# The cross attentions of a two-layer decoder: every engine's order set anew

## The chip, the cores and the metric

The kernel runs on one core of one Trainium2 chip. Times are device microseconds of one execution. The median of three runs of the kernel before is 3571.76 us (3571.15 to 3585.74).

## What is computed

Two decoder layers over 64 sequences of 128 tokens, width 128, fp32. Each layer adds to `x` a self attention, a cross attention on a context of 120 tokens, and a feed-forward part with experts. The change concerns the two cross attentions, `c0` in layer 0 and `c1` in layer 1. Cut to what matters (`c1` differs in its scale, `sqrt(8)`, and in a `log(key_abundance)` added to the scores):

```python
def _L0_xattn_ref(q, k, v, Wq, bq, Wk, bk, Wv, bv, Wo, bo):   # q = layernorm(x); k = v = ctx
    qh = (q @ Wq.T + bq).reshape(B, Sq, HEADS, HEAD_SIZE)     # 16 heads of 8
    kh = (k @ Wk.T + bk).reshape(B, Sk, HEADS, HEAD_SIZE)
    vh = (v @ Wv.T + bv).reshape(B, Sk, HEADS, HEAD_SIZE)
    scores = jnp.einsum('bqhe,bkhe->bhqk', qh, kh) / jnp.sqrt(jnp.float32(E))
    probs = jax.nn.softmax(scores, axis=-1)
    attn = jnp.einsum('bhqk,bkhd->bqhd', probs, vh)
    return attn.reshape(B, Sq, E) @ Wo.T + bo
x = x + _L0_attn_ref(_layernorm(x), ...)            # a0, linear
x = x + _L0_xattn_ref(_layernorm(x), ctx_1024, ctx_1024, ...)   # c0
x = x + _L0_ffn_ref(_layernorm(x), ...)             # f0
x = x + _L1_attn_ref(_layernorm(x), ...)            # a1
x = x + _L1_xattn_ref(_layernorm(x), ctx_1024, ctx_1024, fside_BxS2_0, ...)   # c1
x = x + _L1_ffn_ref(_layernorm(x), ...)             # f1
```

## The kernel before

`x` stays in SBUF through all six phases, which run one after the other with a barrier between them: `a0`, `c0`, `f0`, `a1`, `c1`, `f1`. One function, `attention_phase`, writes the four attentions; `kind` is "linear" (`a0`), "cross" (`c0`), "scrambled" (`a1`) or "weighted" (`c1`), and `cross` is true for `c0` and `c1`.

An attention works through 32 steps of G = 2 sequences. A step `t` passes through four stages in four successive steps of the loop, so that in loop step `t` every engine works on `t`, B = t-1, C = t-2 and D = t-3:

- `t`: the inputs `xn` are transposed (PE `transpose_inputs`, L732; ACT copies them to `lnT`, L451). PE projects queries, keys (L739, L743) and values (L754). ACT writes the fp32r "high part" of queries and keys (`high_parts`, L419), DVE the remainder, the "low part" (`low_parts`, L565). DVE takes the values (L581), POOL spreads them into `v_ext` (L363, L367).
- placing by DMA: SP's queue copies the maxima (`place_maxima`, L265), the high queries (`place_q`, L276, eight transfers), the next context (`load_ctx`, L248), and `q_hi` and `k_blocks` for the scores (`place_for_maxima`, L292 and L295, five transfers). POOL's queue copies the keys (`stacks_k_stack`, L335, three transfers) and the low queries (L350, four transfers), each after the last score product of the step two back.
- B: eight score products (`scores`, L775) into two banks, each followed by a row maximum on DVE (`maximum`, L607). PE transposes the maxima (`transpose_maxima`, L725), ACT copies them to `negmaxT` (`take_maxima`, L425), and SP writes them as row 96 of `q_blocks`.
- C: eight transposed score products less the maximum (`scores_transposed`, L788) into two banks, an exponential on ACT (L457) for each, and eight groups of value products (`values`, L800) into one bank, which ACT copies out after each half (`take_out`, L390).
- D: for each of the two sequences, over one bank `post`: PE transposes the output (`transpose_out`, L705), DVE takes reciprocal and product (`normalise_out`, L506 and L509), PE transposes (`transpose_attended`, L710), DVE copies (`take_attended`, L515), PE projects (`project_out`, L714), DVE adds to `x` (`add_y`, L520).
- for the step to come, DVE and ACT make the layernorm: `stats_of` (L482, L486), `rstd_of` (L378, L381), `normalise` (L494).

The order on each engine is written out by hand. `step(t)` runs through ten slots, and each operation names its slot and its distance in steps. What sets the pace between engines are semaphores alone: every engine executes its list in order, so that a wait holds all that stands behind it on that engine. Two PSUM banks, `misc`, serve the small products of a step in turn: `uses` lists them in order, a use takes bank `pos[name] % 2`, and `take_bank` waits until the last user of that bank has been read. `run_steps` emits the first five steps as straight code, then a loop of two steps per turn, then the rest as straight code.

In `c0` and `c1` the ten slots give this order on each engine (in brackets the distance to `t`; the number behind a name is that of the product of the step, or of the sequence):

```
PE   scores0(-1) xnT values5(-3) scores1 values6 attT0(-3) scores2 scoresT0(-2) values7(-3) y0(-3)
     scores3 scoresT1 q,k scores4 scoresT2 values0(-2) outT1(-3) scores5 scoresT3 values1 v scores6
     scoresT4 values2 attT1(-3) scores7 scoresT5 values3 y1(-3) scoresT6 maxT(-1) scoresT7 outT0(-2) values4
ACT  lnT exp0(-2) exp1 high take1(-3) exp2 exp3 exp4 rstd(+1) exp5 exp6 take0(-2) maxT(-1) exp7
DVE  max0(-1) out0(-3) max1 attT0(-3) max2 max3 y0(-3) low max4 max5 out1(-3) stats(+1) max6
     attT1(-3) v max7 norm(+1) y1(-3)
SP   maxima(-2) high queries(-1) context(+1) q_hi and k_blocks(0)
POOL bias(0) keys(0) low queries(0) v_ext(0)
```

## Time and profile before

| | us |
|---|---|
| median of three runs | 3571.76 |
| profiled execution | 3575.9 |
| its span, first to last instruction | 3574.2 |
| mean granted TensorE clock | 0.886 of full speed |

Busy time of the profiled execution, as a share of its span:

```profile
PE 2929.1 (82%) x21120; PEld 1693.2 (47%) x21120; DVE 2177.0 (61%) x5591; ACT 1712.9 (48%) x3446; POOL 973.9 (27%) x1634
```

PE is TensorE's products, PEld its weight loads, which run beside them. The shares are means over six phases with different limits. `c0` takes about 530 to 1000 us of the span, `c1` about 2450 to 2930. To see what sets the pace of a phase, the reader has to take its own stretch: how long a step takes there (the distance from one step's transfer of the maxima to the next step's), how busy PE is, and what PE waited for.

### The profile page before, as it was taken

To read this page: it belongs to the slowest core of one execution; us is meant where nothing else is said; L and a number is where in the kernel's file an instruction comes from. 1 tells how busy PE (TensorE), PEld (TensorE's weight loads), DVE (VectorE), ACT (ScalarE), POOL (GpSimd) and SP (SyncE) were. 2 spreads that over 40 slices of the span, in tenths; PEclk is the share of its full clock that TensorE was granted. 3 is DMA by queue.
4 is the path that set the end of the run, shared out by engine and by line. 5 is a ranking of instruction groups with operands and counts; after the bars stand their busy time and mean duration, and the time that the engine had idled before them with its cause. 6 is when DMAs were issued, how large, how long until landed. Compare 5 with 4: busy or idle time off the path is not lost. (4 is left out here: it accounts for less than half of the span.)

```text
span 3574.2 us, 72183 instructions
## 1 busy us (share of the span) xinstructions
PE 2929.1 (82%) x21120; PEld 1693.2 (47%) x21120; DVE 2177.0 (61%) x5591; ACT 1712.9 (48%) x3446; POOL 973.9 (27%) x1634
## 2 busy tenths in 40 slices
PE   4777767888849999999668887876888859999997
PEld 2444434454422222222134444443555538888887
DVE  5666665666646666666445555554666646666664
ACT  2222224455538888888534444443555533333332
POOL 4333323333300000000165656552434410000000
PEclk9888888999969999999877878776999969999999
DMA  4333323333336656666254445442434420000001
GB/s 90 50 53 53 53 43 82 85 83 84 80 72 124 120 117 118 117 117 118 54 63 59 63 61 62 59 62 51 88 86 87 88 60 1 1 0 0 0 0 48
DMA packets 240153, 236.93 MB, mean 66 GB/s; under 512 B 154190, under 2 KB 208976, under 8 KB 235700
## 3 DMA queue, kind: packets, MB, share of 16 engines
q1 hardware_dynamic: 197555, 169.75, 25.5%
q0 software_dynamic: 42496, 65.92, 10.8%
q8 instruction: 52, 0.85, 0.1%
q14 instruction: 50, 0.40, 0.0%
HBM read 84.65 MB, written 8.39 MB: 26 GB/s over the span
## 5 line engine op out<-in xcount | busy, mean ns | idle before, releaser
L1030 ACT ACTIVATE f_act_out<-f_hid 128x512 f32<-128x512 f32 x1024 | 529.0, 612 | 129.1 <-PE f_hid L1208 128.1
L607 DVE TENSOR_REDUCE c_negmax<-c_bank 128x4 f32<-128x480 f32 x512 | 332.7, 650 | 268.6 <-PE c_bank L775 268.2
L457 ACT ACTIVATE c_probs<-c_bank 120x512 f32<-120x512 f32 x512 | 305.3, 596 | 338.0 <-PE c_bank L788 336.4
L1414 ACT ACTIVATE f_silu<-f_bank 128x512 f32<-128x512 f32 x256 | 151.6, 598 | 351.8 <-PE f_bank L1541 351.6
L607 DVE TENSOR_REDUCE a_negmax<-a_bank 128x4 f32<-128x512 f32 x256 | 175.5, 686 | 228.8 <-PE a_bank L775 224.9
L1084 DVE SCALAR_TENSOR_TENSOR f_prod<-f_exp,f_b,f_spread 128x512 f32<-128x512 f32 x256 | 188.9, 750 | 201.5 <-PE f_exp L1216 184.7
L800 PE MATMUL a_bank<-a_probs,a_v_ext 128*32 128x128 f32 x4096 | 257.0, 340 | 64.7 <-ACT a_outT L390 56.2
L1216 PE MATMUL f_exp<-f_act_out,f_w 128*32 128x512 f32 x2048 | 291.5, 643 | 1.2 <-DVE f_prod L1084 1.1
L788 PE MATMUL a_bank<-stacks_q_blocks,stacks_k_stack 96*128 96x512 f32 (+1 forms) x512 | 270.6, 531 | 20.6 <-issue 9.8
L1208 PE MATMUL f_hid<-f_h_stack,f_w 50*128 50x512 f32 x1024 | 240.6, 503 | 55.3 <-ACT f_act_out L1030 54.8
L775 PE MATMUL c_bank<-stacks_k_blocks,stacks_q_hi 128*128 128x480 f32 x512 | 254.1, 498 | 21.3 <-DMA stacks_k_blocks<-c_k_parts 19.9
L457 ACT ACTIVATE a_probs<-a_bank 128x512 f32<-128x512 f32 x256 | 154.1, 602 | 241.0 <-PE a_bank L788 239.7
L800 PE MATMUL c_bank<-c_probs,c_v_ext 120*32 120x128 f32 x4096 | 222.3, 292 | 46.2 <-ACT c_outT L390 39.6
L1208 PEld LDWEIGHTS f_hid<-f_h_stack,f_w 50*128 50x128 f32 x1024 | 94.2, 193 | 341.4 <-ACT f_act_out L1030 310.0
L1511 DVE TENSOR_TENSOR f_h<-f_bank,f_silu 128x512 f32<-128x512 f32 x256 | 174.1, 689 | 130.5 <-ACT f_silu L1414 72.2
L1548 PEld LDWEIGHTS f_bank<-f_wd,f_h 128*128 128x128 f32 x2048 | 248.0, 191 | 9.9
L1548 PE MATMUL f_bank<-f_wd,f_h 128*128 128x128 f32 x2048 | 248.8, 275 | 0.0
L788 PE MATMUL c_bank<-stacks_q_blocks,stacks_k_stack 97*120 97x512 f32 x512 | 223.9, 440 | 19.3 <-DMA stacks_q_blocks<-c_negmaxT 18.4
L335 POOL DMA_DIRECT2D stacks_k_stack<-c_k_parts x192 | 108.9, 571 | 479.8 <-PE c_bank L788 450.9
L775 PE MATMUL a_bank<-stacks_k_blocks,stacks_q_hi 128*128 128x512 f32 x256 | 173.6, 679 | 68.3 <-DMA stacks_k_blocks<-a_k_parts 61.3
L339 POOL DMA_DIRECT2D a_k_placed<-a_k_parts x256 | 157.5, 622 | 259.2 <-DVE a_k_parts L565 259.2
L1539 PE MATMUL f_bank<-f_x_hi,f_w_hi 128*128 128x512 f32 x512 | 212.5, 415 | 0.0
(229 smaller groups left out, 5747.5 us busy)
## 6 DMA issues: line engine op xcount, KB each, us to landing
f_spread<-f_scratch SPq DMA_DIRECT2D x256, 256.0 KB, 8.4
stacks_k_stack<-c_k_parts POOLq DMA_DIRECT2D x192, 120.0 KB, 3.2
stacks_q_blocks<-a_q_parts SPq DMA_DIRECT2D x512, 32.0 KB
stacks_q_blocks<-c_q_parts SPq DMA_DIRECT2D x512, 32.0 KB
stacks_k_stack<-a_k_parts POOLq DMA_DIRECT2D x96, 128.0 KB, 4.2
f_h_stack<-f_h_parts SPq DMA_DIRECT2D x96, 128.0 KB, 13.8
stacks_q_blocks<-a_q_parts POOLq DMA_DIRECT2D x256, 32.0 KB, 4.5
stacks_q_hi<-c_q_parts SPq DMA_DIRECT2D x64, 128.0 KB
```

Of the source, the lines that this page charges most:

```text
L457: act.activation(probs[:keys, n, :], scoreT_ps[n % 2][:keys, :], ACT.Exp, scale=scale).then_inc(probs_ready, 1)
L607: dve.tensor_reduce(out=negmax[:, B.ring, :].rearrange("p (j q) -> p j q", j=4)[:, :, g * G + b], in_=score_ps[n % 2][:, 0:4 * keys].rearr ...
L775: pe.matmul(score_ps[n % 2][:, 0:4 * keys], head(q_hi[B.ring][:], g, b, SEQ), heads4(k_blocks[B.ring][:], g, b, keys), start=True, stop=Tr ...
L788: pe.matmul(scoreT_ps[n % 2][:keys, :], head(k_stack[C.ring][0:rows], g, b, keys), heads4(q_blocks[C.ring][0:rows], g, b, SEQ), start=True ...
L800: pe.matmul(out_ps[32 * j:32 * j + 32, g * SEQ:(g + 1) * SEQ], v_ext[:keys, s.ring, b, 4 * g + j, :], probs[:keys, n, j * SEQ:(j + 1) * SE ...
L1030: act.activation(act_out[:, k % 16, :], hid_ps[:, k % HID_BANKS, :], ACT.Gelu).then_inc(act_ready, 1)
L1084: dve.scalar_tensor_tensor(out=prod[:, u % 4, g, :], in0=exp_ps[:, g, :], scalar=b2[:, half:half + 1], in1=spread[s.ring][:, 4 * jj + 2 * ...
L1208: pe.matmul(hid_ps[:, (2 * n + g) % HID_BANKS, :], w1[at:at + ROWS, 128 * c:128 * c + 128], h_stack[s.ring][at:at + ROWS, row, :], start=T ...
L1216: pe.matmul(exp_ps[32 * i:32 * i + 32, g, :], w2[:, 4 * half + i, :], act_out[:, (8 * u + 2 * i + g) % 16, :], start=True, stop=True, tile ...
L1511: dve.tensor_tensor(h[:, n % 4, :], u_ps[n % 2][:], silu[:, n % 2, :], ALU.mult).then_inc(h_ready, 1)
L1539: pe.matmul(ps[:], w_hi[:, col:col + 128], x_h, start=True, stop=False)
L1548: last = pe.matmul(y_ps[e % 2][:, b * EMB:(b + 1) * EMB], h[:, 2 * (e % 2) + c, b * SEQ:(b + 1) * SEQ], wd[:, e, c, :], start=(c == 0), st ...
```

## The change

The slots become twentieths of the old ones (`SLOTS = 200`), every operation gets a due time in a table `AT` (its quotient by 200 is the distance in steps, its remainder the slot), and `due` decides whether an operation stands at a slot. The prologue begins at step -3, so that the layernorm of step 0 comes out of the table, and the loop makes one turn less, with two more steps as straight code. `turns_of_bank` names the users of each of the two shared banks instead of counting them off; in all four attentions each use keeps the bank and the predecessor that it had. For `a0` and `a1` the table gives the same order on every engine as before. For `c0` and `c1` it gives this:

```
PE   scores0(-1) values5(-3) scores1 values6 attT0(-3) q,k scores2 scoresT0(-2) values7(-3) scores3
     scoresT1 y0(-3) scores4 scoresT2 values0(-2) outT1(-3) scores5 scoresT3 values1 scores6 scoresT4
     values2 v scores7 scoresT5 values3 scoresT6 attT1(-3) maxT(-1) y1(-3) scoresT7 values4 outT0(-2) xnT(+1)
ACT  lnT high exp0(-2) take1(-3) exp1 exp2 exp3 exp4 exp5 maxT(-1) take0(-2) exp6 rstd(+2) exp7
DVE  max0(-1) max1 attT0(-3) max2 max3 y0(-3) max4 low max5 max6 out1(-3) max7 attT1(-3) y1(-3)
     stats(+2) v out0(-2) norm(+2)
SP   maxima(-2) high queries(-1) q_hi and k_blocks(0) context(+1)
POOL v_ext(-1) low queries(0) bias(0) keys(0)
```

The same instructions and transfers are executed, each as often as before. The diff, cut: left out are the helpers that only gather lines which stood in `step` before, the same replacement of `pos[...] % 2` by `bank_of[...]` at every use, and DVE's `step`, which is rewritten like ACT's and PE's.

```diff
@@ -90,15 +90,14 @@
     q_blocks, k_stack, q_hi, k_blocks = stacks["q_blocks"], stacks["k_stack"], stacks["q_hi"], stacks["k_blocks"]
     steps_n = BATCH // G
 
-    uses = [("xnT", 0), ("q", 0), ("k", 0), ("v", 0)]
     if cross:
-        uses = [("unused", 0)] + uses
-    if scrambled:
-        uses += [("vback", 1)]
-    if not linear:
-        uses += [("maxT", 1)]
-    pos = {name: n for n, (name, _) in enumerate(uses)}
-    n_max, n_sp, n_pool, n_shift = (4, 8, 4, 4) if scrambled else (5, 8, 7, 1)
+        turns_of_bank = [[("q", 0), ("v", 0)], [("xnT", 0), ("k", 0), ("maxT", 1)]]
+    elif scrambled:
+        turns_of_bank = [[("xnT", 0), ("k", 0), ("vback", 1)], [("q", 0), ("v", 0), ("maxT", 1)]]
+    else:
+        turns_of_bank = [[("xnT", 0), ("k", 0)], [("q", 0), ("v", 0)]]
+    bank_of = {name: n for n, turns in enumerate(turns_of_bank) for name, _ in turns}
+    n_max, n_sp, n_pool, n_shift = (4, 8, 4, 4) if scrambled else (5, 8, 7, 1) if linear else (5, 8, 7, 1)
...
-        SLOTS = 10
-
-        AT = {"act_high": 3, "act_rstd": 6, "dve_low": 3, "dve_stats": 5, "dve_v": 6, "dve_norm": 7}
+        SLOTS = 200
+
+        if cross:
+            AT = {"pe_scores": 203, "pe_scoresT": 444, "pe_xnT": -8, "pe_outT0": 589, "pe_values": [485, 505, 525, 545, 585, 605, 625, 645], 
+                "pe_attT0": 628, "pe_y0": 671, "pe_qk": 40, "pe_outT1": 690, "pe_v": 142, "pe_attT1": 766, "pe_y1": 781, "pe_maxT": 367, 
+                "act_exp": 440, "act_high": 2, "act_take1": 646, "act_rstd": -235, "act_take0": 544, "act_maxT": 343, "act_lnT": 1, 
+                "dve_max": 200, "dve_out0": 570, "dve_attT0": 623, "dve_y0": 665, "dve_low": 88, "dve_out1": 724, "dve_attT1": 741, 
+                "dve_stats": -233, "dve_v": 169, "dve_norm": -218, "dve_y1": 746}
+        else:
+            AT = {"pe_scores": 200, "pe_scoresT": 441, "pe_xnT": 2, "pe_outT0": 583, "pe_values": [484, 504, 524, 544, 584, 604, 624, 644], 
+                "pe_attT0": 625, "pe_y0": 646, "pe_qk": 67, "pe_outT1": 688, "pe_v": 109, "pe_attT1": 730, "pe_y1": 751, "pe_vback": 372, 
+                "pe_maxT": 373, "act_lnT": 0, "act_exp": 441, "act_features": 62, "act_high": 63, "act_take1": 664, "act_rstd": -75, 
+                "act_take0": 566, "act_maxT": 367, "act_group": 188, "dve_max": 200, "dve_mask": 441, "dve_out0": 602, "dve_attT0": 623, 
+                "dve_y0": 664, "dve_features": 65, "dve_low": 66, "dve_out1": 707, "dve_attT1": 728, "dve_stats": -90, "dve_v": 131, 
+                "dve_group_v": 332, "dve_norm": -47, "dve_group_k": 354, "dve_vback": 395, "dve_y1": 776}
         if linear:
-            AT.update({"act_high": 4, "dve_low": 5})
-
-        def values_slot(n):
-
-            return n + 4 if n < 4 else n + 5
+            AT.update({"act_high": 83, "dve_low": 109})
 
         def live(s):
             return not s.static or 0 <= s.off < steps_n
 
+        def due(t, slot, at):
+
+            s = t.back(at // SLOTS)
+            return s if at % SLOTS == slot and live(s) else None
+
+        def starts(t):
+            return t.static and t.off == 0
...
-            loops = (steps_n - lead) // 2
-            for t in range(lead):
+            loops = (steps_n - lead - 2) // 2
+            for t in range(-3, lead):
                 body(Step(0, t))
             with eng.Fori(0, loops) as i:
                 for u in range(2):
                     body(Step(i, lead + u))
-            for t in range(lead + 2 * loops, steps_n + 3):
+            for t in range(lead + 2 * loops, steps_n + 5):
                 body(Step(0, t))
...
-                if cross:
-                    load_ctx(Step(0, 0))
...
-                    if not linear and live(t.back(2)):
-                        place_maxima(t.back(2))
-                    if live(t.back(1)):
-                        place_q(t.back(1))
-                    if cross and live(t.back(-1)):
-                        load_ctx(t.back(-1))
-                    if not linear and live(t):
-                        place_for_maxima(t)
+                    if cross:
+                        if live(t.back(2)):
+                            place_maxima(t.back(2))
+                        if live(t.back(1)):
+                            place_q(t.back(1))
+                        if live(t):
+                            place_for_maxima(t)
+                        if live(t.back(-1)):
+                            load_ctx(t.back(-1))
...
+                def add_bias(s):
+                    pool.wait_ge(xn_done, s.count(1, 1))
+                    pool.tensor_tensor(x_sb[:, s.ds(G), :], x_sb[:, s.ds(G), :],
                                        bo[:].unsqueeze(1).broadcast_to([128, G, EMB]), ALU.add).then_inc(x_biased, 1)
 
+                def place_keys(s):
...
+                def place_low_queries(s):
+                    r = s.ring
+                    need(pool, scoresT_mm, s.back(1).count(8, 0))
+                    pool.wait_ge(qlo_ready, s.count(1, 1))
                     pass_waits(pool)
                     for j in range(4):
                         pool.dma_start(raw_words(q_blocks[r][64 + 8 * j:72 + 8 * j, j, :]), rows_of(q_parts, r, 1, j)).then_inc(stack_low[r], 16)
-                    if not scrambled:
...
+                def extend_values(s):
+                    r = s.ring
+                    pool.wait_ge(vraw_ready, s.count(1, 1))
+                    need(pool, values_mm, s.back(1).count(32, 0))
+                    pass_waits(pool)
...
+
+                def step(t):
+                    if cross:
+                        if live(t.back(1)):
+                            extend_values(t.back(1))
+                        if live(t):
+                            place_low_queries(t)
+                        if live(t):
+                            add_bias(t)
+                        if live(t):
+                            place_keys(t)
+                    elif live(t):
+                        add_bias(t)
+                        place_keys(t)
+                        if scrambled:
+                            place_values(t)
+                        place_low_queries(t)
+                        if linear:
+                            extend_values(t)
...
                     for slot in range(SLOTS):
-                        n = slot - 2
-                        if not linear and live(C) and n >= 0:
-                            act.wait_ge(scoresT_mm, C.count(8, n + 1))
-                            need(act, values_mm, C.count(32, 4 * n - 28))
-                            act.activation(probs[:keys, n, :], scoreT_ps[n % 2][:keys, :], ACT.Exp, scale=scale).then_inc(probs_ready, 1)
-                        if slot == 3 and linear and live(t):
-                            features(t)
-                        if slot == AT["act_high"] and live(t):
-                            high_parts(t)
...
+                        if s := due(t, slot, AT["act_lnT"]):
+                            take_inputs(s)
+                        for n in range(8):
+                            s = due(t, slot, AT["act_exp"] + 20 * n)
+                            if s and not linear:
+                                exponentials(s, n)
+                        if linear and (s := due(t, slot, AT["act_features"])):
+                            features(s)
+                        if s := due(t, slot, AT["act_high"]):
+                            high_parts(s)
+                        if s := due(t, slot, AT["act_take1"]):
+                            take_out(s, 1)
+                        if s := due(t, slot, AT["act_rstd"]):
+                            rstd_of(s)
+                        if s := due(t, slot, AT["act_take0"]):
+                            take_out(s, 0)
+                        s = due(t, slot, AT["act_maxT"])
+                        if s and not linear:
+                            take_maxima(s)
+                        if scrambled and (s := due(t, slot, AT["act_group"])):
+                            group_q(s)
 
...
-                def transpose_maxima(B, t):
-                    take_bank("maxT", t)
+                def transpose_maxima(B):
+                    take_bank("maxT", B)
...
+                                values(s, n)
+                        if s := due(t, slot, AT["pe_xnT"]):
+                            transpose_inputs(s)
+                        if s := due(t, slot, AT["pe_outT0"]):
+                            transpose_out(s, 0)
+                        if s := due(t, slot, AT["pe_attT0"]):
+                            transpose_attended(s, 0)
+                        if s := due(t, slot, AT["pe_y0"]):
+                            project_out(s, 0)
+                        if s := due(t, slot, AT["pe_qk"]):
+                            project_qk(s)
+                        if s := due(t, slot, AT["pe_outT1"]):
+                            transpose_out(s, 1)
+                        if s := due(t, slot, AT["pe_v"]):
+                            project_v(s)
+                        if s := due(t, slot, AT["pe_attT1"]):
+                            transpose_attended(s, 1)
+                        if s := due(t, slot, AT["pe_y1"]):
+                            project_out(s, 1)
+                        if scrambled and (s := due(t, slot, AT["pe_vback"])):
+                            transpose_values(s)
+                        s = due(t, slot, AT["pe_maxT"])
+                        if s and not linear:
+                            transpose_maxima(s)
```

## Rows read from the trace of the kernel before

**Rows 1.** Engines by stretch: stretch, its us, busy us, PEclk, DMA share, GB/s:
```profile
580.00:1000.00 420.00, 358.24 (x3141) 206.10 (x3145) 255.79 (x719) 214.85 (x471) 147.04 (x289) 0.97 0.36 79
2480.00:2880.00 400.00, 350.99 (x3135) 203.50 (x3136) 263.50 (x740) 216.18 (x477) 162.22 (x325) 0.99 0.40 86
3000.00:3200.00 200.00, 200.00 (x1250) 177.94 (x1249) 136.69 (x425) 74.25 (x126) 6.41 (x5) 1.00 0.00 1
```

**Rows 2.** Waits of PE in `c1`, 2507 to 2864: us, times, longest:
```profile
PE c_bank L800 <- ACT c_outT L390: 20.4, 26, 0.8
PE c_bank L705 <- ACT c_outT L390: 19.2, 26, 0.8
PE c_bank L788 <- DMA stacks_q_blocks<-c_negmaxT: 0.3, 1, 0.3
```

**Rows 3.** Waits of PE in `c0`, 602 to 864:
```profile
PE c_bank L788 <- DMA stacks_q_blocks<-c_negmaxT: 8.3, 9, 1.2
```

**Rows 4.** Timeline of SP's queue: start, length, instruction; second and 31st issue of `c0`, of `c1`:
```profile
567.67 0.56 SPq L265 DMA_DIRECT2D stacks_q_blocks<-c_negmaxT  x1
...
971.65 0.56 SPq L265 DMA_DIRECT2D stacks_q_blocks<-c_negmaxT  x1
...
2493.04 0.56 SPq L265 DMA_DIRECT2D stacks_q_blocks<-c_negmaxT  x1
...
2877.53 0.56 SPq L265 DMA_DIRECT2D stacks_q_blocks<-c_negmaxT  x1
```

**Rows 5.** Timeline of one `c1` step: start, length, engine, instruction, [idle before <-releaser]:
```profile
2734.48 0.33 PE L710 MATMUL c_bank<-const_ident,c_attended 128*128 128x128 f32 x1
...
2734.90 0.28 DVE L515 COPY c_attendedT<-c_bank 128x128 f32<-128x128 f32 x1
...
2737.48 0.39 PE L788 MATMUL c_bank<-stacks_q_blocks,stacks_k_stack 97*120 97x512 f32 x1
...
2738.66 0.43 PE L800 MATMUL c_bank<-c_probs,c_v_ext 120*32 120x128 f32 x8 [0.79 <-ACT c_outT L390]
...
2739.73 0.39 PE L788 MATMUL c_bank<-stacks_q_blocks,stacks_k_stack 97*120 97x512 f32 x1
...
2740.05 0.43 PE L800 MATMUL c_bank<-c_probs,c_v_ext 120*32 120x128 f32 x8
...
2743.55 0.28 PE L725 MATMUL c_bank<-const_ident,c_negmax 128*32 128x128 f32 x1
...
2743.64 0.49 PE L788 MATMUL c_bank<-stacks_q_blocks,stacks_k_stack 97*120 97x512 f32 x1
...
2744.88 0.66 PE L705 MATMUL c_bank<-const_ident,c_outT 128*128 128x128 f32 x4 [0.75 <-ACT c_outT L390]
...
2745.82 0.48 PE L775 MATMUL c_bank<-stacks_k_blocks,stacks_q_hi 128*128 128x480 f32 x1
```

**Rows 6.** The same timeline: the maxima's copy on ACT, then POOL's and SP's queues:
```profile
2731.45 0.25 ACT L425 ACTIVATE c_negmaxT<-c_bank 32x128 fp32r<-32x128 f32 x1
...
2731.56 1.71 POOL L335 DMA_DIRECT2D stacks_k_stack<-c_k_parts  x3 [7.14 <-PE c_bank L788]
...
2731.95 0.56 SPq L265 DMA_DIRECT2D stacks_q_blocks<-c_negmaxT  x1
...
2738.83 0.40 SPq L248 DMA_DIRECT2D c_ctxT<-in_ctx  x1
...
2740.15 2.86 SPq L295 DMA_DIRECT2D stacks_k_blocks<-c_k_parts  x4
```

**Rows 7.** DMA issues with us to landing, `c0`, 654 to 667 and 668 to 681:
```profile
stacks_q_blocks<-c_negmaxT SPq DMA_DIRECT2D x1, 16.0 KB, 4.0
...
stacks_q_blocks<-c_negmaxT SPq DMA_DIRECT2D x1, 16.0 KB, 2.9
```

**Rows 8.** Timeline of the fill of `c0`:
```profile
535.87 2.85 SPq L295 DMA_DIRECT2D stacks_k_blocks<-c_k_parts  x4
...
543.52 0.77 PE L775 MATMUL c_bank<-stacks_k_blocks,stacks_q_hi 128*128 128x480 f32 x1 [6.60 <-DMA stacks_k_blocks<-c_k_parts]
```

327 lines of the change are left out of this document (153 added, 174 removed).

## Prediction

> **What bounds the kernel now.** I read the engines by stretch first. In `c0` PE is busy 358 of 420 us, in `c1` 351 of 400, while DVE, ACT and POOL stay at 66% or less [rows 1]. PE is the engine to follow, and it still loses 12 to 15%. Next the pace: 29 steps lie between the second and the 31st issue of the maxima, 403.98 us in `c0` and 384.49 us in `c1`, so 13.93 and 13.26 us a step [rows 4]. Then PE's waits. In `c1` two waits of some 0.75 us stand in every step, both for ACT's copy of the outputs (`c_outT`), and hardly one for a DMA [rows 2]. `c0` has a third, for the transfer of the maxima into `q_blocks`: 8.3 us in 262 us, which is 0.44 us a step [rows 3]. `a0` and `a1` keep their order on every engine, `f0` and `f1` are not touched. So the whole effect has to come out of 32 steps in `c0` and 32 in `c1`.
>
> **The two waits for ACT.** In the old order values0 stands behind scoresT2, and ACT works through exp1 and two high parts before it copies the second half out. From scoresT2 to values0 pass 1.18 us (2737.48 to 2738.66); scoresT3 to values1, the same pair without a wait, takes 0.32 [rows 5]. The loss is 0.86 us. From scoresT7 to outT0 pass 1.24 us (2743.64 to 2744.88) [rows 5], and against the same 0.32 the loss is 0.92. The new ACT order puts take1 right behind exp0, and the high parts ahead of it, where they wait only for q and k, which PE now makes a score product earlier. It puts take0 before exp6 instead of behind it, and PE puts maxT, y1, scoresT7 and values4 ahead of outT0. Between values7 and values0 PE has five products to do, in which ACT needs one exponential and the copy. Both waits should go: 13.26 - 0.86 - 0.92 = 11.48 us in `c1`.
>
> **A new wait.** attT1, maxT and y1 now stand together on PE. y1 needs DVE's copy of what attT1 made. In the old order attT0 begins at 2734.48 and the copy ends at 2735.18, 0.70 us later [rows 5]. The maxima's transpose, all that lies between, occupies PE for 0.09 us (2743.55 to 2743.64) [rows 5], and attT1 itself about as much. What is left is about 0.55 us a step, lost anew. I take 11.48 + 0.55 = 12.05, and give back 0.25, an estimate, for small waits of the old step that are covered now: attT0 stood right behind DVE's out0, which DVE now makes before the step ends. That is 11.8 us by PE's own list. Its bounds: nothing of the small waits comes back and ACT's copy is late by another 0.2 (12.25), or y1's wait is hidden behind a late maximum that PE would have waited for anyway (11.3).
>
> **SP's queue.** Its order gains in one place: `q_hi` and `k_blocks` go ahead of the context. From the maxima's issue (2731.95) to the end of the last `k_blocks` issue (2743.01) pass 11.06 us [rows 6]; the queue is nearly full, and it can't turn in less. Without the context and its gap (0.65, from 2738.83 to the next issue, an estimate by its 0.40 and a gap like that before the maxima) 10.41 us lie before the end of `k_blocks`. It then has to land. The landing takes at most 2.81 us, since scores0 starts at 2745.82 [rows 5] without a wait for it, and at least about 2.34, the 2.9 of the maxima less their 0.56 of issuing [rows 6, 7]. In the new order a step's maxima reach SP some 0.78 us after their transpose began (0.28 transpose, 0.25 copy, 0.25 until the issue) [rows 5, 6]. PE comes from that transpose to scores0 in 2.27 us before (2743.55 to 2745.82), of which 0.92 was the lost wait [rows 5]; with the new wait and with y1 and xnT in between, at 0.28 each as the transpose, it is 2.27 - 0.92 + 0.55 + 0.56 = 2.46. So the loop through SP asks for a step of 10.41 + 2.34 to 2.81 + 0.78 - 2.46 = 11.1 to 11.5 us. That is below 11.8, with 0.3 us to spare. It is the next bound.
>
> **POOL's queue.** The step's `v_ext` goes first, with the one of the step before, and waits for values7, whose consumer stands a whole step later. Low queries now go before the bias and the keys. So the keys' three transfers of 120 KB start not 0.39 us before the maxima [rows 6] but after four small transfers and the bias, an estimated 3 us later. In `c0` the maxima took 4.0 us to land in one step and 2.9 in the next [rows 7], and only the steps of the first kind have the wait. I take the 0.44 us of [rows 3] as gone. Bounds: all of it, or none, 29 x 0.44 = 13 us. The Trainium skill ("DMA: Bandwidth & Descriptors", section "Queues, rings and completion order") says that each DMA engine takes its queues in turn, a packet of each. By that rule neighbouring key transfers delay the maxima wherever both are issued together, and moving them away ends it, as I take it. The trace agrees only in part: in `c1` the same two lie 0.39 us apart and PE waits 0.3 us in 357. If the distance in fact does nothing, the forecast is 13 us higher, about 3488.
>
> **DVE and ACT.** DVE ends its step with out0, which waits for PE's outT0, and norm(+2), which waits for rstd, which waits for stats behind y1; max0 stands behind them. ACT's exp7 and lnT stand behind rstd. Nothing of this is new work, and norm has a step of lead, but the row of handovers is as long as PE's list from y1 to q,k. I cost it at nothing because PE has eleven products there (an estimated 3.5 us, at 0.32 each), and keep up to 0.8 us a step for it in a rival. The bank table, the helpers and the straight code of two more steps I cost at nothing: same predecessor for each use, and both step forms run at one pace. The earlier layernorm and xnT may give 1 us in each fill, against bounds of 3 us either way.
>
> **The sum.** `c1`: 29 x (13.26 - 11.8) = 42 us. `c0`: its 13.93 hold 13.26, the 0.44, and 0.23 more. Part of that rest is clock, granted at 0.97 against 0.99 [rows 1]; I leave 0.2 in: 29 x (13.93 - 12.0) = 56 us. Fill: 1 us each, kept out. Together 98 us from the profiled execution's 3575.9, so 3478, and 4 us less to the median, since that execution stood 4.1 above the 3571.76: 3474.
>
> **The rivals.**
> First, the waits move on (0.20): the chain of handovers through DVE and ACT, or the `post` bank, holds q,k and scores2 by 0.8 us a step. `c1` runs at 12.6, `c0` at 12.8: 19 + 33 = 52 us, 3520. For it: stats, rstd, exp7, lnT and q,k stand in one row. Against it: DVE is busy 66% of `c1` [rows 1].
> Second, nothing won (0.11): y1's new wait, high parts that hold up exp0, and DVE's wait at out0 cost together what the two ACT waits cost, 1.8 us a step. Both phases stay near 13.3 and 13.9, about 3568. It also stands for the case that the new places make no other order where it matters. Against it: 0.55 is the only one of them with a row.
> Third, slower (0.07): the landing of `k_blocks` decides. In the fill the last issue ended at 538.72 and PE's scores0 could start at 543.52, 4.8 us later [rows 8], where `k_blocks` ran beside the keys. With the 1.1 us by which the maxima's landing varies [rows 7] it is 5.9 us: a step of 10.41 + 5.9 + 0.78 - 2.46 = 14.6 us, 39 us more in `c1` and 19 in `c0`, 3630. It decides from 3.1 us of landing on, where the loop reaches 11.8, and makes the kernel slower from about 4.9. Against it: 2.81 at most in the steady steps.
> A lower clock from denser work is no rival: PE busy all of 200 us is granted 1.00 [rows 1].
>
> **How the numbers follow.** The forecast, 0.62, is 3474, with its own range of 3440 (11.3 us in `c1` and 11.5 in `c0`, 57 + 70 us, and the fills) to 3513 (12.25 us, and the wait for the maxima stays in `c0`: 12.9 there; 29 + 30 us). For 8 in 10 most of the first rival comes in: 3440 to 3535. A measurement of this kernel tells 0.5% (18 us) from no change. Faster: 0.62 + 0.20 = 0.82; within 0.5%: 0.11; slower: 0.07.
>
> **What would show it.** The distance of the maxima's issues falls to about 11.8 in `c1` and 12.0 in `c0`; PE's waits for `c_outT` vanish; a wait of y1 (L714's line) for `c_attendedT` of about 0.5 appears; the `c0` wait for `c_negmaxT` goes; SP has hardly a pause left. Wrong would be: waits for `k_blocks` at scores0 (third rival), for `c_lnT` at q,k or for `c_negmax` at scores2 (first), or other phases that change by more than 3 us.

## The result, and the profile after

| us | before | after |
|---|---|---|
| median | 3572.83 (3571.15 to 3585.74) | 3425.21 (3421.81 to 3430.58) |
| ratio after to before | | 0.9581 [0.9555, 0.9606] |
| profiled execution, its span | 3575.9, 3574.2 | 3421.8, 3420.1 |
| mean granted clock | 0.886 | 0.893 |

The change takes 147.6 us off. The forecast was 98 us off, 3474 us, in a range of 3440 to 3535. The direction came out, and the steps did; the size did not, and the time lies below the range.

The engine line of the page after. PE has the 21120 products of before, and a few points more of the span, since the span is shorter:

```profile
PE 2891.2 (85%) x21120; PEld 1677.8 (49%) x21120; DVE 2191.2 (64%) x5591; ACT 1714.5 (50%) x3446; POOL 976.8 (29%) x1634
```

**Where the time went.** I cut each cross attention at three marks: its first weights transfer on SP, the second and the 31st issue of the maxima, and the first transfer of the phase behind it (for `c1` the second, 0.4 us behind the first, in every kernel alike). This gives a fill, 29 steps and a drain. After, by stretch (us of the stretch, then busy us and instructions of PE, PEld, DVE, ACT, POOL, then PEclk, DMA share, GB/s), first `c0`, then `c1`:

```profile
526.40:560.80 34.40, 21.75 (x88) 13.07 (x88) 18.91 (x53) 11.31 (x27) 12.12 (x22) 0.61 0.34 90
560.80:901.30 340.50, 331.36 (x3045) 194.77 (x3045) 262.24 (x715) 210.91 (x464) 147.69 (x290) 1.00 0.52 99
901.30:928.30 27.00, 22.15 (x228) 12.06 (x227) 11.86 (x34) 12.63 (x25) 5.10 (x11) 0.94 0.13 30
2362.70:2396.80 34.10, 21.61 (x96) 13.33 (x96) 19.33 (x53) 11.82 (x28) 13.00 (x25) 0.61 0.35 90
2396.80:2738.10 341.30, 331.46 (x3043) 194.55 (x3036) 261.81 (x713) 209.72 (x462) 160.50 (x319) 1.00 0.52 99
2738.10:2766.60 28.50, 22.82 (x230) 12.43 (x230) 12.25 (x36) 13.26 (x26) 5.63 (x12) 0.91 0.14 30
```

The kernel before, in the same form:

```profile
525.40:567.70 42.30, 21.55 (x90) 13.20 (x91) 18.63 (x49) 12.36 (x29) 13.25 (x24) 0.65 0.35 76
567.70:971.65 403.95, 346.21 (x3047) 199.96 (x3046) 255.21 (x719) 209.60 (x463) 147.68 (x291) 0.98 0.38 83
971.65:1007.30 35.65, 26.49 (x227) 14.29 (x225) 11.40 (x32) 12.13 (x23) 4.07 (x9) 0.78 0.12 23
2450.90:2493.00 42.10, 21.37 (x90) 13.10 (x91) 18.45 (x49) 12.28 (x29) 13.95 (x26) 0.61 0.39 77
2493.00:2877.50 384.50, 338.18 (x3047) 195.94 (x3047) 254.97 (x719) 209.23 (x463) 158.99 (x320) 1.00 0.41 87
2877.50:2920.40 42.90, 33.05 (x227) 17.42 (x225) 11.83 (x34) 12.43 (x24) 4.62 (x11) 0.60 0.10 20
```

| | `c0` before | after | gain | forecast | `c1` before | after | gain | forecast |
|---|---|---|---|---|---|---|---|---|
| fill | 42.3 | 34.4 | 7.9 | kept out | 42.1 | 34.1 | 8.0 | kept out |
| 29 steps | 404.0 | 340.5 | 63.5 | 56 | 384.5 | 341.3 | 43.2 | 42 |
| one step | 13.93 | 11.74 | | 12.0 | 13.26 | 11.77 | | 11.8 |
| drain | 35.6 | 27.0 | 8.6 | none | 42.9 | 28.5 | 14.4 | none |

From the first weights transfer to the next phase's, `c0` went from 481.9 to 401.9 us and `c1` from 469.5 to 403.9, together 145.6 us; the other 8.5 of the 154.1 between the profiled executions lie outside, nearly all in `a1` (678.4 to 670.5 us), whose instructions stand in the same order in both. Over the runs below, `a1` took 670.5 to 681.4 us without an edit to it, so I put those 8 down to no cause. The prediction named other phases that change by more than 3 us as a sign of being wrong; `a1` varies by more than that from build to build, so this sign could not tell.

What the steps were forecast to show is there, except for the wait of `c0`'s scores. Waits of PE after, `c1` 2450 to 2720 (us, times, longest), which answers to [rows 2]; `c0` has the same two lines, 5.8 and 0.6 us in 248 us, and no line for the maxima, against [rows 3]:

```profile
PE c_bank L773 <- DVE c_attendedT L575: 6.3, 23, 0.3
PE c_bank L834 <- DMA stacks_k_blocks<-c_k_parts: 1.0, 3, 0.6
```

Of the waits for `c_outT` one of 0.5 us is left in each phase's 29 steps. One step of `c1` on the timeline, to be held against [rows 5] and [rows 6] (start, length, engine, instruction, [idle before <-releaser]):

```profile
2620.64 0.27 PE L769 MATMUL c_bank<-const_ident,c_attended 128*128 128x128 f32 x1
...
2620.75 0.27 PE L784 MATMUL c_bank<-const_ident,c_negmax 128*32 128x128 f32 x1
2620.95 0.29 DVE L575 COPY c_attendedT<-c_bank 128x128 f32<-128x128 f32 x1 [0.47 <-PE c_bank L769]
2621.14 0.27 ACT L479 ACTIVATE c_negmaxT<-c_bank 32x128 fp32r<-32x128 f32 x1 [0.40 <-PE c_bank L784]
...
2621.30 0.49 PE L773 MATMUL c_bank<-c_wo,c_attendedT 128*128 128x128 f32 x2 [0.28 <-DVE c_attendedT L575]
2621.31 0.59 ACT L444 ACTIVATE c_outT<-c_bank 128x512 f32<-128x512 f32 x1
...
2621.57 0.56 SPq L277 DMA_DIRECT2D stacks_q_blocks<-c_negmaxT  x1
...
2621.96 0.42 PE L859 MATMUL c_bank<-c_probs,c_v_ext 120*32 120x128 f32 x8
...
2622.38 0.63 PE L764 MATMUL c_bank<-const_ident,c_outT 128*128 128x128 f32 x4
...
2622.98 0.46 PE L834 MATMUL c_bank<-stacks_k_blocks,stacks_q_hi 128*128 128x480 f32 x1
...
2628.96 2.85 SPq L307 DMA_DIRECT2D stacks_k_blocks<-c_k_parts  x4
```

attT1, maxT and y1 (L769, L784, L773) stand together, and y1 starts 0.66 us after attT1. take0 (ACT L444) starts at 2621.31, and values4 (L859) at 2621.96, 0.06 us after take0 ended and with no idle time shown: that looks like cover and is not, as e9 and e11 show. From the maxima's issue to the end of the last `k_blocks` issue, 10.24 us pass (2621.57 to 2631.81).

SP's waits for the maxima's copy, 590 to 860, before and after, say how long that queue stands empty. 45.3 us have become 6.6, about 0.3 us a step:

```profile
SPq L219 <- ACT c_negmaxT L425: 45.3, 19, 4.3
```

```profile
SPq L234 <- ACT c_negmaxT L479: 6.6, 12, 0.7
```

### The profile page after: what moved, and what is told of

It reads as the page before. It is cut to its first block and busy times, and to the rows that moved or that the text cites. A ratio compares the mean times of both kernels' runs of the same rounds, so it can differ in the third digit from the quotient of the medians.

```text
span 3420.1 us, 71841 instructions
## 1 busy us (share of the span) xinstructions
PE 2891.2 (85%) x21120; PEld 1677.8 (49%) x21120; DVE 2191.2 (64%) x5591; ACT 1714.5 (50%) x3446; POOL 976.8 (29%) x1634
## 5 line engine op out<-in xcount | busy, mean ns | idle before, releaser
L859 PE MATMUL a_bank<-a_probs,a_v_ext 128*32 128x128 f32 x4096 | 257.8, 341 | 66.3 <-ACT a_outT L444 53.7
L376 POOL DMA_DIRECT2D stacks_q_blocks<-c_q_parts x256 | 141.8, 560 | 416.3 <-PE c_bank L847 383.6
L859 PE MATMUL c_bank<-c_probs,c_v_ext 120*32 120x128 f32 x4096 | 217.2, 285 | 1.1 <-ACT c_outT L444 1.1
L847 PE MATMUL c_bank<-stacks_q_blocks,stacks_k_stack 97*120 97x512 f32 x512 | 214.5, 419 | 0.8 <-DMA stacks_q_blocks<-c_negmaxT 0.8
L859 PEld LDWEIGHTS a_bank<-a_probs,a_v_ext 128*32 128x32 f32 x4096 | 97.1, 124 | 240.5 <-issue 148.1
```

What stands on the lines that cost most here:

```text
L847: pe.matmul(scoreT_ps[n % 2][:keys, :], head(k_stack[C.ring][0:rows], g, b, keys), heads4(q_blocks[C.ring][0:rows], g, b, SEQ), start=True ...
L859: pe.matmul(out_ps[32 * j:32 * j + 32, g * SEQ:(g + 1) * SEQ], v_ext[:keys, s.ring, b, 4 * g + j, :], probs[:keys, n, j * SEQ:(j + 1) * SE ...
```

## Experiments

Each kernel was timed beside the kernel before on its chip; ratios are to that. Diffs are against the kernel of the change, except where "before" is said. All phase lengths are cut as above.

### Which of the parts does it: the table, the queues, or the way the code is laid out

**e1** keeps the new layout of the code (prologue from -3, one loop turn less, the named banks) and goes back to the old places and both old queues.

```diff
-        if cross:
+        if False:
             AT = {"pe_scores": 203, ...
...
-                        if live(t):
-                            place_for_maxima(t)
                         if live(t.back(-1)):
                             load_ctx(t.back(-1))
+                        if live(t):
+                            place_for_maxima(t)
...
-                        if live(t.back(1)):
-                            extend_values(t.back(1))
-                        if live(t):
-                            place_low_queries(t)
                         if live(t):
                             add_bias(t)
-                        if live(t):
                             place_keys(t)
+                            place_low_queries(t)
+                            extend_values(t)
```

> The changed kernel with only its emission kept (prologue from step -3, one loop turn less, two more straight steps, table and due): the cross attentions get the old order on PE, ACT, DVE, SP and POOL. In the change the fill and drain of c0 and c1 together lost 39 us where 2 were forecast. Theory A (the new order does that too): this kernel stands at the kernel before, 3573 +- 5, steps of 13.9 and 13.3 us, fill of c0 42 us, drains 36 and 43 us. Rival B (the emission does it: the earlier layernorm, the straight code at the end): fills and drains lose most of the 39 us here, 3535 to 3545, at unchanged steps.

Measured 3558.92 us, ratio 0.9945 [0.9928, 0.9963]. `c1` 13.38 us a step, as before; `c0` 13.36, where before has 13.93. The small gain is all in `c0`'s steps. The fills are 42.0 and 42.6. The drains were 41.7 and 35.1 us, at granted clocks of 0.65 and 0.88, where before has 35.7 and 42.9: no gain there.

**e2** has the old places with the new SP and POOL orders (the first hunk of e1 alone); **e3** the new places with the old SP and POOL orders (the other two hunks).

> As the first, but SP's and POOL's queues in the new order, and PE, ACT and DVE in the old. Theory A (SP and POOL carry only the third wait of c0): the c0 wait for the maxima's transfer goes, 13 us; c1 stays at 13.3 a step; about 3560. Rival B (the fill was held by k_blocks landing beside the keys, 4.8 us after its issue): besides that each fill loses 5 to 8 us, about 3545. Rival C (the key transfers' distance does nothing): 3573.

> The changed kernel with SP's and POOL's queues in the old order, PE, ACT and DVE in the new one. Theory A (the table is worth the two ACT waits, the queues the rest): c1 at 11.8 to 12.0 a step, c0 about 0.4 slower, 3440 to 3450. Rival B (SP's queue decides: with the context ahead of q_hi and k_blocks these land 0.65 us later than scores0 comes): both phases at 12.2 to 12.4 a step, waits for k_blocks in front of scores0, about 3455 to 3465.

e2: 3536.35 us, 0.9892 [0.9865, 0.9919]; steps 13.22 and 13.21, fills 37.9 and 38.2, drains 36.4 and 37.0. e3: 3481.54 us, 0.9741 [0.9714, 0.9768]; steps 12.50 and 12.18, fills 37.5 and 36.5, drains 26.8 and 28.2.

So the drains' gain comes with the new places alone, and so does most of the steps'. The queues are worth 2.4 to 4.4 us of each fill (e2 against e1, the change against e3), the places some 4 and 6 (e3 against e1). But e3 is 56 us slower than the change by the medians, 47 by the profiled executions, and 34 of these lie in the steps. PE waits there for `k_blocks`, 15.5 and 12.5 us in the 29 steps of `c0` and `c1`, where the change has 0.6 and 1.9. Waits of PE in e3, `c0`, 602 to 900:

```profile
PE c_bank L831 <- DMA stacks_k_blocks<-c_k_parts: 14.4, 14, 1.6
```

### The two queues one by one

**e5** puts back POOL's order alone, **e6** SP's alone (third and second hunk of e1).

> The changed kernel with POOL's queue alone in the old order (bias, keys, low queries, values), SP's in the new. The run with both queues old stood at 12.5 and 12.2 us a step with 28 us of waits for k_blocks, and fills of 37 instead of 34 us. Theory A (SP's order is what the steps need, POOL's only the fill): steps within 0.1 us of the change (11.75), fills 37 us, 3430 to 3436. Rival B (the key transfers beside the other DMAs slow SP's landings): waits for k_blocks come back in part, steps of 12.0 or more, 3440 to 3455.

> The changed kernel with SP's queue alone in the old order (the context ahead of q_hi and k_blocks). Theory A (SP's queue is the next bound, with next to nothing to spare): the 0.65 us by which k_blocks is later shows in full as waits for k_blocks, steps of 12.2 to 12.4, 3455 to 3465. Rival B (0.3 us are to spare, as the prediction had it): 0.35 us a step, 11.9 to 12.1, 3440 to 3448. Rival C (POOL's order was the reason): steps as in the change.

e5: 3430.58 us, 0.9599 [0.9581, 0.9617]; steps 11.73 and 11.72, fills 37.4 and 35.7. e6: 3430.24 us, 0.9600 [0.9584, 0.9617]; steps 11.79 and 11.77, fills 34.1 both. The change itself was 0.9581, and run again 0.9596 (e16 below). Neither queue by itself is worth anything in the steps that can be measured; both together are worth 34 us there, and 56 in the median. The prices don't add up, and the timeline says why. In e3 the last `k_blocks` issue ends at 707.94, the keys are issued 1.9 us behind it, and scores0 starts 3.9 us after that end:

```profile
705.09 2.85 SPq L307 DMA_DIRECT2D stacks_k_blocks<-c_k_parts  x4
...
709.85 1.70 POOL L356 DMA_DIRECT2D stacks_k_stack<-c_k_parts  x3 [6.33 <-PE c_bank L844]
...
711.83 0.48 PE L831 MATMUL c_bank<-stacks_k_blocks,stacks_q_hi 128*128 128x480 f32 x1 [1.45 <-DMA stacks_k_blocks<-c_k_parts]
```

In e6 SP is as late, but POOL's keys come after scores0, which starts 2.36 us after the last issue ended (710.49) and waits for nothing:

```profile
707.64 2.85 SPq L307 DMA_DIRECT2D stacks_k_blocks<-c_k_parts  x4
...
712.85 0.46 PE L834 MATMUL c_bank<-stacks_k_blocks,stacks_q_hi 128*128 128x480 f32 x1
...
715.55 1.70 POOL L356 DMA_DIRECT2D stacks_k_stack<-c_k_parts  x3
```

In e5 the keys stand at their old place, but `k_blocks` goes ahead of the context, and its last issue ends 2.6 us before them (713.59 and 716.21); scores0 does not wait either. Of these three the landing is late only where the keys come 1.9 us behind. The Trainium skill ("DMA: Bandwidth & Descriptors", section "Queues, rings and completion order") says that each DMA engine takes its queues in turn, a packet of each. The traces of e3 and e6 agree: 3.9 us beside three transfers of 120 KB, and at most 2.36 where none is issued beside it (at most, since PE does not wait there).

### ACT's old places

**e4** puts four of ACT's operations back where they were, **e11** only take0 and maxT (behind exp6 and rstd, in that order). The diff is e4's; e11 has its last two numbers.

```diff
-                "act_high": 2, "act_take1": 646, "act_take0": 544, "act_maxT": 343,
+                "act_high": 63, "act_take1": 664, "act_take0": 566, "act_maxT": 367,
```

> The changed kernel with four operations of ACT in their old places: high parts and take1 behind exp1, take0 and maxT behind exp6. Theory A (both waits for ACT's copy of the outputs were ACT's order): they come back, 0.8 us each, less what PE now has in between (maxT, y1, scoresT7 and values4 ahead of outT0): 0.9 to 1.6 us a step, 55 to 95 us more than the change, 3480 to 3520. Rival B (PE's order alone hides them): below 0.3 us a step, under 3445. If the drain's gain came from ACT's order as well, the drains go back from 27 and 28.5 towards 36 and 43 us.

> The changed kernel with take0 and maxT of ACT alone behind exp6; high parts and take1 stay where the change put them. With all four in their old places a step took 16.1 us. values4 needs the bank that take0 empties, and PE has it ahead of outT0 now. Theory A (take0 is most of it: PE waits at values4 for exp6 and for take0, and the maxima start a microsecond later): 1 to 2 us a step more than 11.75, 3490 to 3550. Rival B (the high parts and take1 are most of it): under 0.5 us a step, under 3460.

e4: 3696.81 us, 1.0339 [1.0303, 1.0375], steps 16.10 in both phases. e11: 3599.75 us, 1.0073 [1.0048, 1.0099], steps 14.67 and 14.66. Both are slower than the kernel before, by edits that restore what the kernel before has. I had expected 55 to 95 us more than the change from e4; it is 272. In its 29 steps of `c0` PE's products also take longer, 362.7 us against 331.4, at a granted clock of 0.92. PE's waits, first e4 (600 to 980), then e11 (602 to 980):

```profile
PE c_bank L859 <- ACT c_outT L444: 81.1, 47, 2.2
```

```profile
PE c_bank L859 <- ACT c_outT L444: 54.3, 25, 2.2
```

And one such wait of e11 on the timeline: take0 now stands behind the layernorm's two operations, which wait for `stats`, which waits for y1, and values4 waits for take0:

```profile
700.41 0.30 ACT L432 ACTIVATE c_logvar<-c_mv,const_eps_ln 128x2 f32<-128x2 f32 x1 [1.55 <-DVE c_mv L546]
700.74 0.20 ACT L435 ACTIVATE c_rstd<-c_logvar 128x2 f32<-128x2 f32 x1
700.90 0.60 ACT L444 ACTIVATE c_outT<-c_bank 128x512 f32<-128x512 f32 x1
...
701.55 0.43 PE L859 MATMUL c_bank<-c_probs,c_v_ext 120*32 120x128 f32 x8 [2.18 <-ACT c_outT L444]
```

values4 goes into the one bank that take0 empties. So it waits for take0 itself and cannot be take0's cover.

### q and k, and the layernorm

**e14** puts the projections of q and k back, `pe_qk` from 40 to 67. **e7** puts back the four places of the layernorm and its transpose (`act_rstd` -75, `dve_stats` -90, `dve_norm` -47, `pe_xnT` 2).

> The changed kernel with PE's projection of queries and keys alone in its old place, behind scoresT1. Theory A (the rest of the fill's gain, 4 us a phase beyond POOL's queue, is the earlier q,k): fills go from 34 to 37 or 38 us. Rival B (it is something else): fills within 1 us of 34. In the steps ACT's high parts, now first in ACT's list, hold exp0 back until PE comes to q,k, and scoresT2 waits for exp0: over 1 us a step more, 3490 or more, if ACT's and PE's places have to fit one another as the run with take0 showed.

> The changed kernel with stats, rstd, norm and xnT in their old places (layernorm one step ahead instead of two, xnT at the start of the step that uses it). Theory A (the earlier layernorm is what shortens the fill beyond the queues' part): fills go from 34 back to 38 us, the steps hardly move, 3430 to 3437. Rival B (the new place gives DVE and ACT room in every step): steps longer by 0.2 us or more, over 3440.

e14: 3522.68 us, 0.9859 [0.9839, 0.9879]; steps 13.18 and 13.27, fills 39.5 both. e7: 3426.96 us, 0.9585 [0.9568, 0.9603]; steps 11.77 and 11.74, fills 35.2 and 34.8. The layernorm's new places are worth nothing in the steps and some 0.7 us in each fill. Without q's and k's place the steps are as long as before's in `c1`. ACT's high parts stand ahead of exp0 and hold it when q is late: in e14 ACT waits up to 3.3 us for q's product, in the change up to 1.8. Waits of PE in e14, `c0`, 602 to 900:

```profile
PE c_bank L847 <- ACT c_probs L503: 17.4, 22, 0.8
```

This is one more product that waits for ACT, 0.8 us a step. The rest of the 1.4 us by which the step is longer is PE's busy time, 349.2 us in 29 steps against 331.4.

The fills of e14 are 5 us longer than the change's, more than the 3 or 4 expected, but hardly by waits. The fill of `c0` in e14, in the form used above:

```profile
526.80:566.30 39.50, 25.68 (x88) 14.21 (x88) 19.20 (x53) 11.21 (x27) 12.10 (x22) 0.55 0.32 82
```

Of the 5.1 us by which it is longer, 3.9 are PE's busy time (25.68 us against 21.75), at a granted clock of 0.55 against 0.61, and only 1.2 are idle. Up to the first issue of the maxima both kernels take the same (23.3 and 23.4 us). From there to the second e14 takes 16.2 us at a granted clock of 0.51, the change 11.0 at 0.84. `c1` shows the same.

### What bounds the changed kernel

**e8** takes SP's queue down. It had written the high queries of `c0` and `c1` twice, to rows 0 and 32; POOL now issues the second four of the eight.

```diff
-    ... (5, 8, 7, 1) if linear else (5, 8, 7, 1)
+    ... (5, 8, 7, 1) if linear else (5, 4, 11, 1)
...
                             place_low_queries(t)
+                        if live(t):
+                            place_high_queries(t)
```

**e9** moves attT1 from behind scoresT6 to ahead of values3, so that DVE's copy is done before y1. **e10** is both.

```diff
-                "pe_attT1": 766,
+                "pe_attT1": 744,
```

> The changed kernel with four of the eight high query transfers moved from SP's queue to POOL's, behind the low queries. Theory A (SP's queue, 11.1 us full, and PE's list stand within 0.2 us of each other at 11.75): the steps fall to what PE's list needs, 11.5 to 11.65, 3412 to 3420. Rival B (PE's list alone sets the step): 11.75, 3425. Rival C (the four transfers on POOL push the keys and hold up PE two steps later): over 3430.

> The changed kernel with one operation moved: attT1 of PE goes from behind scoresT6 to ahead of values3, so that values3 and scoresT6 (0.8 us) lie between it and y1, which waited 0.28 us for DVE's copy in each step of the change. Theory A (this wait is a real loss on PE's list): the wait goes, 0.2 to 0.3 us a step, but SP's queue, 11.1 to 11.5 us long, begins to hold scores0 for k_blocks: 11.55 to 11.65 a step, 5 to 12 us less, 3414 to 3421. Rival B (y1's wait is covered by take0, for which values4 waits anyway): steps at 11.75, 3425.

> The move of attT1 and the four high query transfers on POOL together; the second alone gave 11.68 us a step. Theory A (PE's list is the bound once SP has room): 11.68 less 0.25, 11.4 to 11.5 us a step, 3400 to 3412. Rival B (y1's wait is covered by take0): 11.68, 3422.

e8: 3423.19 us, 0.9578 [0.9562, 0.9594], steps 11.68 both. e9: 3420.91 us, 0.9572 [0.9556, 0.9589], steps 11.70 and 11.62. e10: 3415.28 us, 0.9554 [0.9538, 0.9571], steps 11.51 both. SP waits 58.4 us for maxima in e8 where the change waits 6.6 (590 to 860), and the step falls by 0.06 in `c0` and 0.09 in `c1`: SP is not the bound by itself. In e9 y1's wait is gone, and values4 has it instead. With attT1 early, the room on SP is worth 0.19 and 0.11 us a step (e10 against e9), so the two bounds stood close together. Waits of PE in e9, `c0`, 602 to 850:

```profile
PE c_bank L859 <- ACT c_outT L444: 9.1, 21, 0.5
```

**e13** is e10 with ACT's take0 ahead of its copy of the maxima, `"act_take0": 544` to `542`. **e16** is the change again, on e13's chip.

> The kernel with the early attT1 and four high query transfers on POOL (11.51 us a step, PE waiting 0.42 us a step for take0 ahead of values4), and take0 put ahead of ACT's maxT. Theory A (take0's end is now what values4 waits for, and values3 is done 0.5 us before the maxima's transpose): the wait goes, 0.2 to 0.4 us a step, 11.1 to 11.3 us, 3390 to 3405. Rival B (the maxima, copied 0.4 us later, come late to the first transposed score product two steps on): waits for c_negmaxT, 11.5 or more.

> The changed kernel itself, on the chip of this call, to compare the version above with: 3425 +- 5, steps of 11.75 us, fills of 34 and drains of 27 to 28.5 us; a1, whose order never changed, anywhere between 670 and 681 us as in the runs so far.

e13: 3406.47 us (3400.64 to 3409.62), 0.9537 [0.9521, 0.9553]. e16: 3432.48 us (3421.23 to 3434.51), 0.9596 [0.9575, 0.9617]. The intervals lie apart, so e13 beats both kernels, the change by 26 us on the same chip. Its 29 steps by stretch, `c0` and `c1`:

```profile
558.80:885.40 326.60, 325.71 (x3049) 196.25 (x3045) 258.84 (x716) 209.20 (x463) 210.52 (x406) 1.00 0.56 103
2393.20:2717.90 324.70, 324.57 (x3049) 196.22 (x3045) 258.79 (x716) 208.60 (x463) 223.46 (x435) 1.00 0.55 103
```

PE is busy nearly all of both, 11.26 and 11.20 us a step: its own list is the length of the step now.

### The drain, and `c0`'s third wait

**e12** is the kernel before, in which PE makes 64 transposes more at the end of each of the two phases, 54 of them in the drain as it is cut here. They do nothing for the output: their bank is overwritten. They only keep PE at work between its waits.

```diff
+                def keep_busy(t, n):
+                    pe.wait_ge(vraw_ready, min(t.off, steps_n))
+                    for _ in range(n):
+                        pe.transpose(misc[0][:, 0:SEQ], const["ident"][:], const["ident"][:])
...
+                    ending = cross and t.static and t.off >= steps_n - 1
...
+                        if ending and slot == 2:
+                            keep_busy(t, 10)
+                        if ending and t.off >= steps_n and slot in (4, 9):
+                            keep_busy(t, 4)
```

> The kernel before, with 10 small transposes on PE ahead of the first transposed score product and 4 ahead of the outputs' waits, in the last steps of c0 and c1 only, into a bank that nobody uses there; their results are not used. In the drains of the kernel before the granted clock was 0.78 and 0.60, and PE's products took 26.5 and 33 us where those of the change take 22.5 at 0.92. Theory A (the drain's gain is half clock, half waits: PE stops for the maxima's late transfer and its clock falls): with PE kept busy the clock stays above 0.9 and the drains take 32 to 34 us instead of 36 and 43, 5 to 15 us less in all. Rival B (the clock falls for another reason, the end of the score products): drains as before or longer by the 1 to 2 us of the transposes. The steps of c0 tell besides whether their alternation of 13.45 and 14.15 us is of that kernel or of that run.

Measured 3566.28 us, 0.9978 [0.9966, 0.9990]. The drains of e12:

```profile
977.10:1011.40 34.30, 27.24 (x281) 17.55 (x279) 11.24 (x32) 12.11 (x23) 4.04 (x9) 1.00 0.13 25
2878.10:2910.90 32.80, 26.86 (x281) 17.52 (x279) 11.60 (x34) 12.37 (x24) 4.55 (x11) 0.98 0.14 26
```

With 54 products more, PE is busy 26.9 us in `c1`'s drain where before has 33.05 without them, because the clock is granted at 0.98 and not at 0.60, and the drain is 10 us shorter (42.9 to 32.8). `c0`'s, which had 0.78, gains 1.3. Together the drains of e12 take 67.1 us. With the old order and without these products they take 78.6 before, 76.8 in e1, 73.4 in e2 and 77.6 in e15; with the new order 55.5. So keeping PE at work is worth some 6 to 12 us in both drains. Of what then remains down to 27.0 and 28.5 us, idle time explains all in `c1` (4.3 us; PE is idle for 9.9 us before and 5.7 after) and in `c0` 4.3 of 7.3 us (9.2 and 4.9); for the other 3 no run gives a cause.

**e15** is the kernel before with one loop turn less: its last two looped steps are straight code.

```diff
-            loops = (steps_n - lead) // 2
+            loops = (steps_n - lead - 2) // 2
```

> The kernel before with one loop turn less and two more steps as straight code, nothing else. With the whole new emission and the old order c0 ran at 13.36 us a step, without the alternation of 13.45 and 14.15 us that the kernel before has shown in two profiles (13.93 and 14.03 on average). Theory A (the loop's length or the code's place does it): c0 at 13.3 to 13.4, 3556 to 3562. Rival B (the prologue does it, which lets the two steps of a turn fall into another rhythm): c0 at 13.9 to 14.05, 3573 +- 6.

Measured 3561.94 us, 0.9967 [0.9955, 0.9979]; steps 13.54 and 13.29. Its waits of PE in `c0`, 569 to 962, where before has 13.5 us in 14 waits over its 29 steps:

```profile
PE c_bank L788 <- DMA stacks_q_blocks<-c_negmaxT: 4.2, 5, 1.9
```

The third wait falls to a third although neither a place nor a queue moved. In e1 it is 3.7 us, in e2 1.8, in e3, where POOL's keys are where they were, there is none.

## Why the forecast was right in the steps and wrong in the sum

**The two waits for ACT.** Right. Both are gone, and 29 steps of `c1` gained 43.2 us against the 42 forecast. The agreement to 1 us is luck in part, since the terms missed in both directions. In `c1`'s 29 steps the two waits held 42.5 us of idle time, where 1.78 us a step makes 51.6; the new wait holds 7.9, where 0.55 makes 16; and PE's busy time fell by 6.7 us (338.2 to 331.5), which no term names. The 0.25 us a step given back "for small waits", 7 us, is not found: PE's idle time apart from these waits fell by 1.9 us.

The reason given for take0 was wrong in one point. "PE puts maxT, y1, scoresT7 and values4 ahead of outT0" counted values4 as cover for take0. values4 needs the bank that take0 empties, so three products cover it and not four. y1's new wait hid that: take it away (e9) and values4 waits 0.43 us a step. Move take0 and maxT behind exp6 and rstd (e11), and the step is 2.9 us longer.

**The new wait.** Right in its place and its cause, too large in size: attT1 to y1 0.66 us, forecast 0.70, and a wait at y1 in every step, but of 0.27 us, where 0.55 was put on it. Taken away by itself (e9) it gives 0.05 us a step in `c0` and 0.15 in `c1`, since values4 then waits. With values4's wait and SP's queue out of the way too (e13) the step of `c1` is 11.20, 0.57 less.

**SP's queue.** Right as a next bound, nearly full: 10.24 us from the maxima to the end of `k_blocks`, forecast 10.41, and about 0.3 us a step in which the queue is empty. The 0.3 us of the forecast were something else, the room in the loop through `k_blocks` and scores0, and there they are too few: e6 issues `k_blocks` behind the context, some 0.65 us later, which should have cost 0.35 us a step, and the step is 0.05 and 0.00 longer, with 0.3 us of waits for `k_blocks` in 248. Only the lower end of the forecast, a loop of 11.1 us, fits that. e13's 11.20 has SP relieved of four transfers, so whether the loop at eight would hold 11.1 to 11.5 was not seen.

**POOL's queue.** The term of 13 us for `c0`'s third wait came out (no such wait, landing 2.2 us against the 3.0 of before), and its reason is not shown. By the reason, the keys' distance ends the wait. But one loop turn less takes 9 of the 13.5 us (e15), and the new places with the old POOL queue take all (e3, and e5, which lands the maxima in 2.2 us with the keys old). In the new order maxT stands ahead of scoresT7, so the maxima are issued before the keys, which wait for scoresT7. That accounts for e3 and e5; why the loop's length sets it is open. The 0.2 us a step that the forecast left in `c0` "for the rest" is gone too, 11.74 against 11.77 in `c1`: with the same mechanism gone both phases run alike. That is the 7.5 us by which `c0`'s steps beat the forecast (56 to 63.5). Part of it is PE's busy time, which fell by 14.9 us there (346.21 to 331.36, the granted clock from 0.98 to 1.00) and by 6.7 in `c1`.

**DVE and ACT at nothing.** Right: no wait for `c_lnT` at q,k, and one of 0.2 us for `c_negmax` in all the steps. From y1 to q,k pass 3.37 us of PE's list (2621.30 to 2624.67), estimated 3.5, though the list has nine entries there and not eleven. The price if that cover goes was put at 0.8 us a step. e4 and e11 say 4.3 and 2.9 for a change of one engine alone, though at another product: values4, which waits through take0, rstd and stats for y1. So the first rival, "the waits move on", was priced too low for such a chain. That it stayed away because all engines' places moved together is my reading of e4 and e11.

**The fill.** This is the first term that failed: "1 us each, kept out" against 7.9 and 8.0. The instructions in it are the same but for a few, and PE's busy time too (21.55 to 21.75 us in `c0`), so all 8 us are idle time. Three of them were in the rows of the prediction: [rows 8] has PE's scores0 wait until 543.52 for `k_blocks`, whose last issue ended at 538.72, and the text priced that 4.8 us, beside the keys, as a danger of a rival, but not as something that the new POOL order takes away. The fill of `c0` after, and before it POOL's keys of before:

```profile
535.80 2.84 SPq L307 DMA_DIRECT2D stacks_k_blocks<-c_k_parts  x4
...
539.21 1.69 POOL L356 DMA_DIRECT2D stacks_k_stack<-c_k_parts  x3
...
540.50 0.77 PE L834 MATMUL c_bank<-stacks_k_blocks,stacks_q_hi 128*128 128x480 f32 x1 [3.23 <-DMA stacks_k_blocks<-c_k_parts]
```

```profile
537.00 1.69 POOL L335 DMA_DIRECT2D stacks_k_stack<-c_k_parts  x3 [4.11 <-DVE c_k_parts L565]
```

The keys start 3.4 us behind the start of the `k_blocks` issue instead of 1.1, and `k_blocks` lands 1.9 us after its last issue instead of 4.8. Putting POOL's order back (e5) loses 3.0 us in `c0`'s fill and 1.6 in `c1`'s. The other 4 to 6 us come with the new places (e3 against e1). The layernorm's have 0.8 and 0.7 of them (e7), which the text had guessed at 1, and for the rest no run says which. q and k are not shown to be it: e14's fills are 5 us longer than the change's, but 3.9 of that is busy time at a lower clock, while what the change took out is idle time.

**The drain.** The second, and larger: not costed, 8.6 and 14.4 us. In `c0` 4.3 us of it are idle time and 4.3 busy time, in `c1` 4.2 and 10.2. PE makes about the same products (227 and 228 or 230), so the busy time is the clock: granted 0.78 and 0.60 before, 0.94 and 0.91 after. PE waits for up to 2 us at a time in the old drain, and the granted clock of the stretch is a mean of both levels, 2.4 and 1.2 GHz. Its waits in `c1`'s drain before, 2877.5 to 2920.4, of which the new order has neither:

```profile
PE c_bank L705 <- ACT c_outT L390: 2.5, 4, 0.8
PE c_bank L788 <- DMA stacks_q_blocks<-c_negmaxT: 2.4, 2, 2.0
```

e12 shows that keeping PE at work in these waits takes `c1`'s drain from 42.9 to 32.8 us, with 54 products more; what changed for the drain's own products is the clock. The Trainium skill ("TensorE: Matmul & The Clock Gate", section "Part 1: The HAM clock gate (the "warmup" mystery)") says that a block of the hardware sets PE's clock by how busy PE has been recently. The traces agree: 0.60 with these waits, 0.98 with e12's products between them. "A lower clock from denser work is no rival" was right and looked the wrong way: in these drains idle time, not density, takes the clock, so an order that removes waits gives time back twice. How much of it falls on which drain is chance: e1, with the old order, had 0.65 and 0.88 where before had 0.78 and 0.60, and e13's `c0` drain fell to 0.73 and took 32.5 us. Over the four kernels with the old order the two drains together stand 17.9 to 23.1 us above the change's, so the gain itself is no chance.

**The sum.** By the profiled executions: steps 106.7 against 98, fills and drains 38.9 against nothing, outside 8.5 against nothing. The sentence that failed is "the whole effect has to come out of 32 steps in `c0` and 32 in `c1`": it has the drain in its count, and the sum then took 29 steps and put nothing for what lies outside them. The third rival, a `k_blocks` that lands late, is a real mechanism (e3) and in the steps needs both queues in their old order.

**Left open.** Why one turn of the loop more or less changes the rhythm in which `c0` waits; whether the 8 us outside have a cause; which of the new places shorten the fills; why the granted clock stays low for longer in e14's fills; whether the gain of q and k in the steps is by exp0 alone, since e14 undoes it in one place only.
